# Cross softmax: raw exponentials are transposed, the gate is applied out of PSUM, the reciprocal sums to the output tiles, and a minimum serves as the bias

## The chip, the cores and the metric

The kernel runs on all 8 cores of one Trainium2 chip; each core takes 4 of the 32 batches and runs the same program, and nothing passes between cores. The metric is the device time in microseconds of the slowest core. PE is TensorE, DVE is VectorE, ACT is ScalarE, POOL is GpSimd and SP is SyncE. They run their own queues, each strictly in order, and wait for one another by semaphores.

## What is computed

One decoder layer in three stages, each with a pre-norm and a residual: self-attention over 64 keys chosen for each query, cross-attention to a context of 120 tokens, and a mixture of 8 experts. The change is mainly in the cross-attention, which the reference gives as

```python
logits = jnp.einsum('bhqd,bhkd->bhqk', q, k) / jnp.sqrt(jnp.asarray(dh, q.dtype))
neg = (1.0 - mask.astype(q.dtype)) * -1000000000.0
logits = logits + neg[:, None, :, :]
attn = jax.nn.softmax(logits, axis=-1)
attn = attn * group_prob[:, None, :, :]
out = jnp.einsum('bhqk,bhkd->bhqd', attn, v)
out = out.transpose(0, 2, 1, 3).reshape(query.shape[0], -1, H * dh)
return out @ wo_k + wo_b
```

with 16 heads of width 16, 256 queries and 120 keys. `group_prob` (the gate) is one matrix for all heads. The self-attention has a softmax of its own and a score `sum_h w_h * sigmoid(s_h)` from which the keys are chosen.

## The kernel before

Two stages follow one another: `self_attention` for all four batches, then `cross_and_feed` for all four. In each, a text lists small pieces of work (`SELF_ORDER`, `CROSS_ORDER`), and each engine walks through the same list and takes its own part of every piece. The order in this text is therefore the order in each engine's queue. Names are `c_` for cross-attention, `f_` for the experts, `b_` and `a_` for self-attention. `pipeline` shifts the batches: in one round of `CROSS_ORDER` the `f_` pieces are those of a batch and the `c_` pieces those of the next one (projections of its context `c_ct`, `c_kv` and of its queries `c_xt`, `c_q` still one further). So the cross stage has a first round with `c_` alone, three rounds with both, and a last one with `f_` alone.

PE writes into eight PSUM banks, `psb`. Four belong to the `f_` pieces and four to the `c_` pieces; a class `Fills` deals them out in the order of the list, and a piece can be filled only when the one four fills earlier has been drained.

Within a round the cross softmax goes, for four heads `i` and half of the queries `t` at a time (eight such items):

- `c_l`: PE computes the logits of four heads (L1798, a helper for all projections); DVE adds the mask and takes the maximum (L1665, its result read by a second small instruction), into `lm`, a part of `w_raw`;
- `c_lx`: DVE negates the maxima (L1675);
- `c_e`: ACT takes the exponentials, four instructions with the sums of the rows (L1431);
- `c_r`: DVE inverts four sums (L1682);
- `c_m`: four DVE instructions multiply a head by its inverse sum and by the gate (L1212); for two of the eight items, `POOLED`, POOL does it in two instructions (L1207, L1208);
- `c_p`: PE transposes the four heads (L1867); ACT copies them from PSUM to `ptc` (L1441).

Then `c_o.f` (L1882) multiplies by the values for eight heads, `f` = 0 or 1, `c_ol` splits the result into a high half (ACT, L1451) and a low half (DVE, L1692), `c_w` is the output projection, `c_n2` and `c_x2` the next norm and `c_x3` its transposition. `f_gt` and `f_g2` give the router's logits, `f_rt.0` to `f_rt.19` are its twenty small DVE steps, `f_gu.e` the two first products of an expert (ACT's tanh L1496, DVE's L1744), `f_cb` spreads the routing weights (L1934), `f_h` and `f_hh` make the expert's activations in halves (POOL's low half L1376), and `f_dn` (L1948) is the last product, added by L1783.

In the self stage `a_si` gives the tanh of the selection score (ACT, L503) into an SBUF tile `sig`, `a_sc` sums it over the heads with weights (DVE, L730 and L732), `a_tk` takes the largest; `b_s` masks the logits with a maximum (L805) and negates and scales the maxima (L811), `b_e` takes exponentials (L560).

Of the kernel before, what the change touches and what calls it, by code (L numbers as in the profile page):

```python
# [1086 lines left out]
FINISHED = (NIT - len(POOLED), len(POOLED))


def finisher(i, t):  # L1090


    n = i * T + t
    pooled = n in POOLED
    return int(pooled), sum((m in POOLED) == pooled for m in range(n + 1))
# [18 lines left out]
def cross_and_feed(nc, keep, both, ctxt, gp, mask, out, w2, batches=B):  # L1114
# [6 lines left out]
    with ExitStack() as ctx:  # L1121
# [56 lines left out]
        nmx_ready, exp_done = sem("nmx_ready"), sem("exp_done")  # L1178
        pc_ready = [sem("pc_ready0"), sem("pc_ready1")]
# [13 lines left out]
                   [s for s in stages if s[0] in ("c_ct", "c_kv", "c_xt", "c_q", "c_l", "c_p", "c_o", "c_w", "c_x3")])  # L1193

        def finish(eng, unit, link, k, i, t):
            mine, count = finisher(i, t)
            if mine != int(unit is nc.gpsimd):
                return
# [869 lines left out]
```

## Time and profile before

| | |
|---|---|
| time, median of 3 runs | 474.98 us (474.93 to 501.77) |
| time of the profiled execution | 474.78 us |
| its span, slowest core | 473.0 us (the eight cores: 470.7 to 473.0) |
| granted TensorE clock, mean of a core | 0.946 to 0.964 |
| PE busy | 401.3 us |
| DVE busy | 393.8 us |
| ACT busy | 309.3 us |
| POOL busy | 245.9 us |
| DMA, all queues | 14.07 MB, 30 GB/s mean |

The span counts from the first to the last instruction of a core; the time holds some 1.8 us more. The times of instructions within the execution are counted from the start of the span. The self stage reaches to about 274 us, the cross stage from there to the end. Matmuls overlap one another, so the distance from start to start tells what one costs in a row, and an instruction's own duration is longer.

### The profile page before, as it was taken

Reading aid. Unit: us, or ns where it says so; the run is one execution under the profiler, and the core shown is the slowest. Engines: PE = TensorE matmul, PEld = TensorE weight load, DVE = VectorE, ACT = ScalarE, POOL = GpSimd, SP = SyncE. Lnnn points to the kernel's source line nnn. Section 1 sums busy time; section 2 is a strip of 40 time slices with the busy share of each in tenths; the row PEclk is TensorE's granted clock in tenths of the full one; section 3 lists DMA queues with packets and bytes.
Section 4 is the critical chain, followed back from the end, with each engine's and each line's share of the span. In section 5 each row is a group of like instructions: output and inputs, shape, how many; then the busy total and the mean of one; then the engine's idle time right before and its main releaser. Section 6 shows DMA issues by size and latency. Waiting matters only on the chain. (4 is left out here: it accounts for less than half of the span.)

```text
span 473.0 us, 10118 instructions; the slowest of 8 cores (470.7 to 473.0 us)
## 1 busy us (share of the span) xinstructions
PE 401.3 (85%) x2992; PEld 354.0 (75%) x2992; DVE 393.8 (83%) x1556; ACT 309.3 (65%) x988; POOL 245.9 (52%) x381
## 2 busy tenths in 40 slices
PE   0685998999989999899978965769699969968897
PEld 0584886899877997789866844459679958957796
DVE  3679879997799987978677699788999999899683
ACT  2663799848996499954998717818573675377232
POOL 3144577847878478674788575432254136032204
PEclk9997999999999999999897988779899989998999
DMA  8913000020000300001100040010011000100000
GB/s 214 292 41 59 8 2 3 1 67 1 2 2 1 67 3 1 1 3 26 23 1 1 1 121 13 0 40 14 9 27 33 2 11 12 34 1 2 24 0 24
DMA packets 10401, 14.07 MB, mean 30 GB/s; under 512 B 5004, under 2 KB 8044, under 8 KB 10220
## 3 DMA queue, kind: packets, MB, share of 16 engines
q1 hardware_dynamic: 10348, 13.43, 11.0%
q8 instruction: 25, 0.41, 0.4%
q14 instruction: 28, 0.23, 0.2%
HBM read 11.64 MB, written 1.05 MB: 27 GB/s over the span
## 5 line engine op out<-in xcount | busy, mean ns | idle before, releaser
L380 POOL TENSOR_TENSOR s_sm<-s_sm,s_rinv 128x512 f32<-128x512 f32 x64 | 65.7, 1050 | 18.4 <-DVE s_rinv L818 18.2
L560 ACT ACTIVATE s_sm<-s_sm,s_nm 128x256 f32<-128x256 f32 x128 | 65.4, 568 | 0.4 <-DVE s_nm L811 0.4
L1431 ACT ACTIVATE w_raw<-w_raw,x_nmx 128x120 f32<-128x120 f32 x128 | 48.8, 389 | 10.7 <-DVE x_nmx L1675 10.6
L805 DVE CUSTOM_DVE_ANT_0 s_sm<-s_ps,s_mb 128x256 f32<-128x256 f32 x128 | 47.2, 419 | 5.7 <-PE s_ps L852 3.4
L1376 POOL TENSOR_TENSOR x_hrl<-x_hf,x_hrh 128x256 fp32r<-128x256 f32 x32 | 23.9, 767 | 50.2 <-ACT x_hrh L1488 49.9
L1212 DVE SCALAR_TENSOR_TENSOR w_raw<-w_raw,x_rs,x_gpt 128x120 f32<-128x120 f32 x96 | 45.4, 538 | 0.0
L360 POOL TENSOR_TENSOR s_rs<-front_f,s_t 128x320 f32<-128x320 f32 x32 | 29.0, 906 | 25.7 <-DVE s_t L780 25.0
L574 ACT ACTIVATE s_pt<-s_ps 128x512 f32<-128x512 f32 x64 | 39.3, 654 | 4.0 <-PE s_ps L1040 2.4
L1040 PE MATMUL s_ps<-idn,s_sm 128*128 128x128 f32 x256 | 37.4, 280 | 5.2 <-POOL s_sm L380 3.0
L1798 PE MATMUL x_ps<-x_x2th,wh 128*128 128x256 f32 (+1 forms) x136 | 40.1, 295 | 1.5 <-DVE x_x2tl L1535 1.5
L852 PE MATMUL s_ps<-s_kt,s_qt 128*128 128x256 f32 x256 | 40.0, 300 | 0.9 <-issue 0.9
L1867 PE MATMUL x_ps<-idn,w_raw 128*120 128x128 f32 x128 | 22.6, 315 | 20.0 <-DVE w_raw L1212 19.5
L1798 PE MATMUL x_ps<-x_x2th,wl 128*128 128x256 f32 (+1 forms) x136 | 38.7, 285 | 0.0
L1798 PE MATMUL x_ps<-x_x2tl,wh 128*128 128x256 f32 (+1 forms) x136 | 38.7, 285 | 0.0
L1040 PEld LDWEIGHTS s_ps<-idn,s_sm 128*128 128x128 f32 x256 | 28.4, 142 | 12.1 <-issue 7.1
L852 PEld LDWEIGHTS s_ps<-s_kt,s_qt 128*128 128x128 f32 x256 | 34.8, 199 | 1.8 <-issue 1.4
L852 PE MATMUL s_ps<-wh,xnth 128*128 128x384 f32 (+2 forms) x96 | 34.8, 363 | 1.5 <-DVE xntl L671 1.5
L1867 PEld LDWEIGHTS x_ps<-idn,w_raw 128*120 128x120 f32 x128 | 16.4, 156 | 25.2 <-DVE w_raw L1212 23.0
L852 PE MATMUL s_ps<-s_pt,s_va 128*64 128x256 f32 x256 | 34.2, 395 | 0.0
L1207 POOL TENSOR_TENSOR w_raw<-w_raw,x_rs 128x480 f32<-128x480 f32 x8 | 8.4, 1054 | 47.9 <-DVE x_rs L1682 47.9
L560 ACT ACTIVATION_READ_ACCUMULATOR s_sm<-s_sm,s_nm 128x1 f32 x128 | 33.1, 259 | 0.0
L852 PE MATMUL s_ps<-wl,xnth 128*128 128x384 f32 (+2 forms) x96 | 32.6, 340 | 0.0
(232 smaller groups left out, 1426.9 us busy)
## 6 DMA issues: line engine op xcount, KB each, us to landing
w_raw<-in_w SPq DMA_DIRECT2D x8, 385.0 KB, 5.6
s_sm<-in_w SPq DMA_DIRECT2D x4, 512.0 KB, 9.1
s_pt<-in_w SPq DMA_DIRECT2D x2, 512.0 KB, 9.0
s_g1t<-in_w SPq DMA_DIRECT2D x2, 512.0 KB, 11.2
w_raw<-in_w SPq DMA_DIRECT2D x1, 1024.0 KB, 6.5
x<-in_x SPq DMA_DIRECT2D x1, 768.0 KB, 14.2
x_kbd<-front_r SPq DMA_DIRECT2D x48, 15.0 KB, 1.8
out_dram<-x_ob SPq DMA_DIRECT2D x3, 256.0 KB, 2.7
```

Of the source, the lines that this page charges most:

```text
L360: nc.gpsimd.tensor_tensor(rs[:, t, :], t1[:, t, :], t2[:, t, :], ALU.add).then_inc(summed, 1)
L380: nc.gpsimd.tensor_tensor(two, two, rinv[:, u % DEEP, 2 * j:2 * j + 2].unsqueeze(2) .broadcast_to([P, 2, L]), ALU.mult).then_inc(pr_ready[ ...
L560: ins = nc.scalar.activation(sm[:, u % DEEP, h, :], sm[:, u % DEEP, h, :], ACT.Exp, bias=nm[:, u % DEEP, h:h + 1], scale=SCALE, accum_out= ...
L574: fb.drained(nc.scalar.activation(pt[:, u % 2, :, j * 2 * P:(j + 1) * 2 * P], fb.bank(s)[:, :].rearrange("p (k n) -> p k n", k=T), ACT.Cop ...
L805: ins = nc.vector.tensor_tensor_reduce(out=sm[:, u % DEEP, h, :], in0=fb.bank(s)[:, i * L:(i + 1) * L], in1=mb[:, t, :], scale=1.0, scalar ...
L852: return nc.tensor.matmul(out, lhs, rhs, start=start, stop=stop)
L1040: ins = nc.tensor.transpose(fb.bank(s)[:, o:o + P], sm[:, u % DEEP, 2 * j + i, c * P:(c + 1) * P], idn[:, :])
L1212: ins = unit.scalar_tensor_tensor(lm[:, t, h, :], lm[:, t, h, :], rs[:, t, h:h + 1], gpt[:, t, :], ALU.mult, ALU.mult)
L1376: nc.gpsimd.tensor_tensor(hr["l"][:, e, :], hf[:, e % 4, :], hr["h"][:, e, :].bitcast(F), ALU.subtract)\
L1431: ins = nc.scalar.activation(lm[:, t, h, :], lm[:, t, h, :], ACT.Exp, bias=nmx[:, t, h:h + 1], accum_out=sm[:, t, h:h + 1])
L1798: ins = nc.tensor.matmul(out, lhs(a, c), rhs(b, c), start=(n == 0), stop=(n == last))
L1867: ins = nc.tensor.transpose(fc.bank(s)[0:LC, j * P:(j + 1) * P], lm[:, t, i * HC + j, :], idn[:, :])
```

## The change

In the cross softmax DVE takes the minimum of the negated logits in place of the maximum, so that the result is the bias of the exponential and `c_lx` goes; the exponential gets the scale -1. `c_m` goes, with POOL's share. PE transposes the raw exponentials. `c_p` is drained by DVE, which multiplies with the gate there; the host passes the gate transposed, and it is fetched into `gpt` as 120 rows. The inverse sums are taken once for eight heads (`c_r.f`), each sum repeated for the 16 columns of its head, as two instructions of 128 columns. A new piece `c_rb.f` transposes them (PE) and copies them to `rsb` (ACT). `c_ol` multiplies the output tile by `rsb`, and a new piece `c_oh` rounds it to the high half (ACT) and takes the low half (POOL). `c_w` waits for a new semaphore `ox_ready`.

In the self stage `b_s` does the same with a minimum, scaled, so that its extra instruction goes, and `b_e` waits for the two halves of its logits apart. ACT writes the tanh of `a_si` back into its PSUM bank, DVE reads it from there, and the bank is free only after `a_sc`; the tile `sig` goes.

```diff
 CROSS_ORDER = ordered("""
...
-    f_rt.11 c_l.3.0 c_e.1.0 c_e.1.1 f_gu.3 f_rt.12 c_xb f_gv.2 c_m.0.1 f_rt.13 c_e.2.0 c_kv f_gv.3
-    f_rt.14 f_gu.4 f_rt.15 c_r.1.0 c_lx.2.1 c_p.0.0 f_cp f_rt.16 c_r.1.1 c_r.2.0 c_p.0.1 f_rt.17
-    c_m.1.0 f_rt.18 c_xn c_lx.3.0 f_rt.19 c_l.3.1 f_gu.5 f_gv.4 c_m.1.1 c_e.2.1 c_lx.3.1 c_p.1.0
-    f_cb.0 f_gv.5 f_h.0 c_e.3.0 c_m.2.0 c_r.2.1 f_cb.1 c_p.1.1 f_h.1 c_m.2.1 c_e.3.1 c_r.3.0 w_down
-    c_kb.0 f_h.2 f_hh.0 f_h.3 c_r.3.1 c_m.3.0 f_hh.1 c_m.3.1 f_gu.6 f_cb.2 c_p.2.0 f_hh.2 c_o.0
-    c_ol.0 f_gv.6 c_p.2.1 f_h.4 f_h.5 f_hh.3 f_gu.7 c_p.3.0 c_p.3.1 c_xt c_o.1 f_cb.3 c_ng^ c_ol.1
+    f_rt.11 c_l.3.0 c_e.1.0 c_e.1.1 f_gu.3 f_rt.12 c_xb f_gv.2 f_rt.13 c_e.2.0 c_kv f_gv.3
+    f_rt.14 f_gu.4 f_rt.15 c_p.0.0 f_cp f_rt.16 c_r.0 c_rb.0 c_p.0.1 f_rt.17
+    f_rt.18 c_xn f_rt.19 c_l.3.1 f_gu.5 f_gv.4 c_e.2.1 c_p.1.0
+    f_cb.0 f_gv.5 f_h.0 c_e.3.0 f_cb.1 c_p.1.1 f_h.1 c_e.3.1 w_down
+    c_kb.0 f_h.2 f_hh.0 f_h.3 c_r.1 c_rb.1 f_hh.1 f_gu.6 f_cb.2 c_p.2.0 f_hh.2 c_o.0
+    c_ol.0 c_oh.0 f_gv.6 c_p.2.1 f_h.4 f_h.5 f_hh.3 f_gu.7 c_p.3.0 c_p.3.1 c_xt c_o.1 f_cb.3 c_ng^ c_ol.1 c_oh.1
     f_gv.7 f_hh.4 c_v f_h.6 f_h.7 f_hh.5 c_q.0 c_w f_hh.6 c_n2 f_hh.7 c_x2 c_kb.1 c_q.1 f_dn.0
 """)
...
+        rsb, of = x2n, x2n_norm
...
@@ POOL
+                elif kind == "c_oh":
+                    f, = a
+                    pool.wait_ge(ox_hi, k * CT + f + 1)
+                    nc.gpsimd.tensor_tensor(ox["l"][:, f, :], of[:, f, :], ox["h"][:, f, :].bitcast(F), ALU.subtract)\
+                        .then_inc(ox_ready, 1)
@@ ACT
                     for h in range(i * HC, (i + 1) * HC):
                         ins = nc.scalar.activation(lm[:, t, h, :], lm[:, t, h, :], ACT.Exp,
-                                                   bias=nmx[:, t, h:h + 1], accum_out=sm[:, t, h:h + 1])
+                                                   bias=nmx[:, t, h:h + 1], scale=-1.0, accum_out=sm[:, t, h:h + 1])
...
+                elif kind == "c_rb":
+                    f, = a
                     fc.wait_full(act, s)
...
+                    fc.drained(nc.scalar.activation(rsb[:, f, :], fc.bank(s)[:, 0:L], ACT.Copy), s)
+                elif kind == "c_oh":
...
+                    nc.scalar.activation(ox["h"][:, f, :], of[:, f, :], ACT.Copy).then_inc(ox_hi, 1)
@@ DVE
+                elif kind == "c_r":
+                    f, = a
+                    dve.wait_ge(exp_done, k * NIT + (f + 1) * (HPT // HC) * T)
...
+                    for t in range(T):
+                        ins = nc.vector.reciprocal(rs[:, t, :].rearrange("p (h d) -> p h d", d=DX),
+                                                   sm[:, t, f * HPT:(f + 1) * HPT].unsqueeze(2)
+                                                   .broadcast_to([P, HPT, DX]))
+                    ins.then_inc(rs_ready, 1)
+                elif kind == "c_p":
                     i, t = a
+                    fc.wait_full(dve, s)
+                    dve.wait_ge(gp_in, 16 * (k + 1))
...
+                    fc.drained(nc.vector.tensor_tensor(
+                        ptc[0:LC, i * HC:(i + 1) * HC, t * P:(t + 1) * P],
+                        fc.bank(s)[0:LC, :].rearrange("p (h q) -> p h q", q=P),
+                        gpt[0:LC, t * P:(t + 1) * P].unsqueeze(1).broadcast_to([LC, HC, P]), ALU.mult), s)
                 elif kind == "c_ol":
...
+                    fc.wait_full(dve, o)
+                    fc.wait_drained(dve, ("c_rb", k, f))
...
+                    fc.drained(nc.vector.tensor_tensor(of[:, f, :], fc.bank(o)[:, 0:L], rsb[:, f, :], ALU.mult), o)
@@ PE
                 elif kind == "c_p":
...
-                    pe.wait_ge(pc_ready[mine], k * FINISHED[mine] + count)
+                    pe.wait_ge(exp_done, k * NIT + i * T + t + 1)
...
+                elif kind == "c_rb":
+                    f, = a
+                    pe.wait_ge(rs_ready, k * CT + f + 1)
+                    fc.wait_free(pe, s)
+                    for t in range(T):
+                        ins = nc.tensor.transpose(fc.bank(s)[:, t * P:(t + 1) * P],
+                                                  rs[:, t, :], idn[:, :])
+                    fc.filled(ins, s)
...
@@ self_attention, DVE (a_sc) and ACT (a_si)
-                    fa.wait_drained(dve, ("a_si", k, t, j))
+                    si = ("a_si", k, t, j)
+                    dve.wait_ge(sig_ready, (k * T + t) * HI // 2 + j + 1)
...
-                        ins = nc.scalar.activation(sig[:, j, i, :], fa.bank(s)[:, i * L:(i + 1) * L], ACT.Tanh,
-                                                   bias=half[:, h:h + 1], scale=0.5)
+                        here = fa.bank(s)[:, i * L:(i + 1) * L]
+                        ins = nc.scalar.activation(here, here, ACT.Tanh, bias=half[:, h:h + 1], scale=0.5)
```

## Rows read from the trace of the kernel before

**Rows 1.** The page, part 1: busy time, share, instructions of PE.

```profile
PE 401.3 (85%) x2992; PEld 354.0 (75%) x2992; DVE 393.8 (83%) x1556; ACT 309.3 (65%) x988; POOL 245.9 (52%) x381
```

**Rows 2.** Busy by stretch: length, PE, PEld, DVE, ACT, POOL, clock, DMA, GB/s.

```profile
80.00:140.00 60.00, 58.39 (x464) 51.44 (x464) 53.70 (x204) 48.98 (x155) 42.15 (x64) 1.00 0.06 15
...
320.00:365.00 45.00, 40.04 (x315) 36.21 (x314) 42.31 (x199) 26.82 (x101) 15.25 (x32) 0.96 0.08 21
365.00:410.00 45.00, 40.07 (x309) 35.86 (x310) 42.50 (x192) 26.70 (x101) 14.57 (x20) 0.96 0.06 16
```

**Rows 3.** Waits: engine, line, releaser: us in total, times, longest.

```profile
PE x_ps L1867 <- DVE w_raw L1212: 19.5, 9, 3.8
```

**Rows 4.** Timeline of PE, middle round: start, us, engine, line, operation, idle before.

```profile
375.63 1.09 PE L1867 MATMUL x_ps<-idn,w_raw 128*120 128x128 f32 x8
376.81 0.90 PE L1798 MATMUL x_ps<-x_kbd,front_r 128*128 128x480 f32 x3
377.54 0.28 PE L1798 MATMUL x_ps<-x_x2th,wh 128*128 128x256 f32 x1
...
382.94 1.00 PE L1867 MATMUL x_ps<-idn,w_raw 128*120 128x128 f32 x4 [3.82 <-DVE w_raw L1212]
...
386.38 0.42 PE L1798 MATMUL x_ps<-x_x2th,wh 128*128 128x256 f32 x1
...
404.93 0.65 PE L1810 MATMUL x_ps<-idn,x_x2n_norm 128*128 128x128 f32 x4
```

**Rows 5.** Timeline of PE, the round after that.

```profile
426.13 0.65 PE L1867 MATMUL x_ps<-idn,w_raw 128*120 128x128 f32 x4 [3.05 <-DVE w_raw L1212]
...
428.21 0.56 PE L1798 MATMUL x_ps<-x_x2th,wh 128*128 128x256 f32 x1
```

**Rows 6.** Groups by line and shape: count, busy us, mean ns, idle before.

```profile
L1212 DVE SCALAR_TENSOR_TENSOR w_raw<-w_raw,x_rs,x_gpt 128x120 f32<-128x120 f32 x96 | 45.4, 538 | 0.0
...
L1376 POOL TENSOR_TENSOR x_hrl<-x_hf,x_hrh 128x256 fp32r<-128x256 f32 x32 | 23.9, 767 | 50.2 <-ACT x_hrh L1488 49.9
...
L732 DVE SCALAR_TENSOR_TENSOR front_f<-front_f,s_wt 128x256 f32<-128x256 f32 x24 | 19.0, 790 | 1.4 <-ACT front_f L503 0.6
...
L1744 DVE SCALAR_TENSOR_TENSOR x_gs<-x_sg,x_ps 128x256 f32<-128x256 f32 x32 | 13.2, 412 | 1.3 <-ACT x_sg L1496 1.2
...
L1702 DVE TENSOR_TENSOR x_x2n<-x_ps,x_xb 128x512 f32<-128x512 f32 x4 | 2.7, 686 | 2.0 <-PE x_ps L1798 2.0
```

**Rows 7.** Timeline of DVE, the first full round.

```profile
328.03 2.87 DVE L1212 SCALAR_TENSOR_TENSOR w_raw<-w_raw,x_rs,x_gpt 128x120 f32<-128x120 f32 x4
...
341.29 1.09 DVE L1212 SCALAR_TENSOR_TENSOR w_raw<-w_raw,x_rs,x_gpt 128x120 f32<-128x120 f32 x4
```

**Rows 8.** Timeline of POOL, the first full round.

```profile
328.19 1.00 POOL L1207 TENSOR_TENSOR w_raw<-w_raw,x_rs 128x480 f32<-128x480 f32 x1 [8.19 <-DVE x_rs L1682]
```

**Rows 9.** Reciprocals, one line each: count, ns min/median/max, first and last start, shapes.

```profile
L1587 DVE RECIPROCAL x_wr<-x_ws x4: 152/152/166, 338.1 to 458.4; 128x2 f32<-128x2 f32 x4
...
L1682 DVE RECIPROCAL x_rs<-x_sm x32: 147/172/181, 284.7 to 431.7; 128x4 f32<-128x4 f32 x32
...
L1573 DVE RECIPROCAL x_sc<-x_sc x4: 238/246/248, 321.4 to 451.5; 128x16 f32<-128x16 f32 x4
```

**Rows 10.** Timeline of ACT: first exponentials of two items in a row.

```profile
414.56 0.39 ACT L1431 ACTIVATE w_raw<-w_raw,x_nmx 128x120 f32<-128x120 f32 x1
...
416.07 0.39 ACT L1431 ACTIVATE w_raw<-w_raw,x_nmx 128x120 f32<-128x120 f32 x1
```

**Rows 11.** Busy by stretch, around the stop at 426; the clock is third last.

```profile
419.00:422.00 3.00, 2.09 (x16) 2.00 (x17) 3.00 (x18) 0.50 (x5) 0.47 (x1) 1.00 0.00 0
...
427.00:429.00 2.00, 2.00 (x14) 2.00 (x13) 2.00 (x9) 2.00 (x10) 0.00 (x0) 0.62 0.00 0
429.00:431.00 2.00, 2.00 (x11) 2.00 (x11) 2.00 (x10) 2.00 (x10) 0.00 (x0) 0.53 0.04 8
```

**Rows 12.** Timeline of PE in the first self-attention batch.

```profile
41.70 1.12 PE L914 MATMUL s_ps<-idn,xn 128*128 128x128 f32 x4 [5.88 <-DVE xn L663]
```

More of the change, by code:

```diff
@@ L26 @@
 MASKED = -1e30
-LOWEST = -3.0e38
+HIGHEST = 3.0e38
 TAKEN = -64.0
@@ L276, in _ @@
                 sp.dma_start(w2_raw[:, here], w2[:, here]).then_inc(both.w2_in, 16)
-            sp.wait_ge(sig_used, batches * T * HI // 2)
+            for j in range(HI // 2):
+                fa.wait_drained(sp, ("a_si", batches - 1, T - 1, j))
             sp.wait_ge(mask_made, batches)
@@ L347, in _ @@
                     if k:
-                        pool.wait_ge(sig_used, k * T * HI // 2)
+                        for j in range(HI // 2):
+                            fa.wait_drained(pool, ("a_si", k - 1, T - 1, j))
                     nc.gpsimd.tensor_scalar(wt1[:, t, :], wth[:, t, :], 1.0, None, ALU.add).then_inc(wt_ready, 1)
@@ L1084 @@
 RT = 20
-POOLED = (1, 3)
 NIT = HX // HC * T
[L1087 to L1095, printed above, removed]
-CROSS_ORDER = ordered("""
-    c_norm f_dn.1~ c_x3~ c_l.0.0 c_lx.0.0 c_l.0.1 c_l.1.0 f_rt.0 f_gt f_gu.0 f_rt.1 c_lx.0.1 f_g2
-    f_rt.2 c_e.0.0 c_lx.1.0 f_rt.3 c_l.1.1 f_rt.4 c_ct f_rt.5 f_gv.0 f_rt.6 c_r.0.0 f_gu.1 f_rt.7
-    c_l.2.0 f_rt.8 c_e.0.1 f_gu.2 c_lx.1.1 c_lx.2.0 f_rt.9 f_gv.1 f_rt.10 c_l.2.1 c_r.0.1 c_m.0.0
-    f_rt.11 c_l.3.0 c_e.1.0 c_e.1.1 f_gu.3 f_rt.12 c_xb f_gv.2 c_m.0.1 f_rt.13 c_e.2.0 c_kv f_gv.3
-    f_rt.14 f_gu.4 f_rt.15 c_r.1.0 c_lx.2.1 c_p.0.0 f_cp f_rt.16 c_r.1.1 c_r.2.0 c_p.0.1 f_rt.17
-    c_m.1.0 f_rt.18 c_xn c_lx.3.0 f_rt.19 c_l.3.1 f_gu.5 f_gv.4 c_m.1.1 c_e.2.1 c_lx.3.1 c_p.1.0
-    f_cb.0 f_gv.5 f_h.0 c_e.3.0 c_m.2.0 c_r.2.1 f_cb.1 c_p.1.1 f_h.1 c_m.2.1 c_e.3.1 c_r.3.0 w_down
-    c_kb.0 f_h.2 f_hh.0 f_h.3 c_r.3.1 c_m.3.0 f_hh.1 c_m.3.1 f_gu.6 f_cb.2 c_p.2.0 f_hh.2 c_o.0
-    c_ol.0 f_gv.6 c_p.2.1 f_h.4 f_h.5 f_hh.3 f_gu.7 c_p.3.0 c_p.3.1 c_xt c_o.1 f_cb.3 c_ng^ c_ol.1
+CROSS_ORDER = ordered("""
+    c_norm f_dn.1~ c_x3~ c_l.0.0 c_l.0.1 c_l.1.0 f_rt.0 f_gt f_gu.0 f_rt.1 f_g2
+    f_rt.2 c_e.0.0 f_rt.3 c_l.1.1 f_rt.4 c_ct f_rt.5 f_gv.0 f_rt.6 f_gu.1 f_rt.7
+    c_l.2.0 f_rt.8 c_e.0.1 f_gu.2 f_rt.9 f_gv.1 f_rt.10 c_l.2.1
+    f_rt.11 c_l.3.0 c_e.1.0 c_e.1.1 f_gu.3 f_rt.12 c_xb f_gv.2 f_rt.13 c_e.2.0 c_kv f_gv.3
[4 more added lines that the diff above has]
+    c_ol.0 c_oh.0 f_gv.6 c_p.2.1 f_h.4 f_h.5 f_hh.3 f_gu.7 c_p.3.0 c_p.3.1 c_xt c_o.1 f_cb.3 c_ng^ c_ol.1 c_oh.1
     f_gv.7 f_hh.4 c_v f_h.6 f_h.7 f_hh.5 c_q.0 c_w f_hh.6 c_n2 f_hh.7 c_x2 c_kb.1 c_q.1 f_dn.0
@@ L1192, in cross_and_feed @@
         fc = Fills(psb[4:8], full[4:8], free[4:8],
[L1193 to L1198, printed above, removed]
-            eng.wait_ge(rs_ready, k * NIT + i * T + t + 1)
-            if count == 1:
-                eng.wait_ge(gp_in, 16 * (k + 1))
-            heads = slice(i * HC, (i + 1) * HC)
-            if mine:
-                these = lm[:, t, heads, :]
-                link(unit.tensor_tensor(these, these, rs[:, t, heads].unsqueeze(2).broadcast_to([P, HC, LC]), ALU.mult))
-                ins = unit.tensor_tensor(these, these, gpt[:, t, :].unsqueeze(1).broadcast_to([P, HC, LC]),
-                                         ALU.mult)
-            else:
-                for h in range(i * HC, (i + 1) * HC):
-                    ins = unit.scalar_tensor_tensor(lm[:, t, h, :], lm[:, t, h, :], rs[:, t, h:h + 1], gpt[:, t, :],
-                                                    ALU.mult, ALU.mult)
-            ins.then_inc(pc_ready[mine], 1)
+                   [s for s in stages if s[0] in ("c_ct", "c_kv", "c_xt", "c_q", "c_l", "c_p", "c_rb", "c_o", "c_w", "c_x3")])
         dn_raw = w2_raw[:, n_lm:n_lm + N_W2 - O_DN]
@@ L1885, in _ @@
                 elif kind == "c_w":
-                    for f in range(CT):
-                        fc.wait_drained(pe, ("c_o", k, f))
+                    pe.wait_ge(ox_ready, (k + 1) * CT)
                     fc.wait_free(pe, s)
```

100 lines of the change are left out of this document (41 added, 59 removed).

## The prediction

> **What bounds the kernel now.** I read the page's engine line first [rows 1]. PE is busy for 85% of the span and DVE for 83%, so neither decides alone. The busy time by stretch [rows 2] splits the program. In self-attention (80 to 140 us) PE works 58.4 of 60 us: there DVE's savings are mostly hidden. In the cross stage two neighbouring rounds of 45 us show DVE at 42.3 and 42.5 us and PE at 40.0 and 40.1, so each has little left and the order of their work decides. In the waits [rows 3] PE stands 19.5 us in all before the probability transposes at L1867, released by DVE's L1212, the instruction that this change removes. That is the whole prize on offer.
>
> A round runs so: from `c_x3` up to the matmuls of `f_gu.4` PE works without a gap; then it stops in front of `c_p.1.0` until DVE has multiplied (3.82 us idle at 382.94 [rows 4]); then it goes on to `f_gu.6` at 386.38 and to the next `c_x3` at 404.93, 18.55 us later. I walk this middle round and price the two others that carry both batches like it. Its neighbour [rows 5] shows the same idle (3.05 us).
>
> **The sum is made against the profiled execution**, 474.8 us (span 473.0 and 1.8 around it); the median shown, 475.0, is the same within 0.2. A measurement of this kernel tells about 2%, 9.5 us, from no change.
>
> **What goes from DVE.** The 96 multiplications of L1212 take 45.4 us [rows 6], 11.4 a round. They are dear because POOL multiplies beside them: a four takes 2.87 us while POOL's L1207 runs from 328.19 and 1.09 us without it [rows 7, 8]. The Trainium skill says why ("SBUF — State Buffer", section "Who interferes with whom"): a DVE instruction with two SBUF inputs shares a port with POOL's reads, one with a single SBUF input does not. By that rule the change would take the contention away with the multiplications, and the time would fall as in the first rival below. The negations `c_lx` and eight small reciprocals go too, some 2 us a round. ACT loses eight copies of L1441.
>
> **What DVE gets.** Eight gates `c_p` from PSUM, 120x512: the nearest row is the PSUM plus SBUF addition of 512 columns, 0.69 us [rows 6], about 0.61 from start to start, 4.9 us a round. And four reciprocals `c_r`, each of 128 columns, because every sum is now inverted sixteen times over. No row has this width. 2, 4 and 16 columns take 152, 172 and 246 ns [rows 9], 6 to 7 ns for each further column, so 128 take about 0.95 us, 1.9 for a pair. As a bound below stands a plain 128-column instruction, about 0.27 us (a quarter of the uncontended four of rows 7). I take 0.95, since these rows are the same operation and grow with the width. The Trainium skill has a rule here that speaks against the change ("VectorE: DVE Perf Modes", section "First, the fixed hardware budget"): the reciprocal repeats a divide step eight times. Taken as eight cycles a column at the 0.96 GHz that it gives for VectorE ("Trainium Kernel Development and Optimization", section "NeuronCore Architecture"), 128 columns would be 1.07 us, an estimate, and the sum below would be 1.4 us higher.
>
> DVE's balance is still about 4 us a round to the good (13.4 out, 4.9 and 3.8 in, 0.7 for instruction starts). So I would forecast a gain if the order let it through.
>
> **The added waits.** PE gets `c_rb.0` and `c_rb.1`, two transposes each, about 0.25 us by L1867's eight in 1.09 [rows 4]. They are cheap, but they stand in PE's queue and wait for `c_r`. The walk, in the times of before:
>
> 1. PE ends `f_gu.4` at 375.6 and transposes `c_p.0.0`, 0.5 us, for it no longer waits for DVE. The next item is `c_rb.0`. Before DVE reaches `c_r.0` come: hand-over 0.15, ACT's tanh of `f_gu.4` 0.38, DVE's product 0.34, a routing step 0.08, the gate 0.61, a step 0.08, the pair 1.9, hand-over 0.15; 3.7 in all. `c_rb.0` starts at 379.3, after 3.2 us of idle PE. Behind it wait `c_p.0.1`, `c_l.3.1` and `f_gu.5`.
> 2. These take 0.25, 0.5, 0.73 and 1.42 us: `f_gu.5` is done at 382.2. In ACT's queue its tanh stands ahead of the exponentials `c_e.2.1`, `c_e.3.0` and `c_e.3.1`. Three of them at 1.51 us each (start to start [rows 10]) with 0.4 for tanh and hand-over end at 387.1.
> 3. `c_r.1` needs all eight, so its pair ends at 389.1; `c_rb.1` runs to 389.5, and only then `f_gu.6` starts, behind it in PE's queue. Before, `f_gu.6` started at 386.38 and waited for no exponential. The round is 3.1 us longer here. PE's idle time before `c_rb.1` is 4 to 5 us.
>
> In the stretch behind I let the 18.55 us stand: the wait for the last L1212 goes, and two smaller ones come, 0.6 us of `c_o.1` for the last gate and some 0.4 us of `c_w`, for the low half now goes through DVE, ACT and POOL (0.77 us for 256 columns [rows 6]) instead of ACT and DVE (0.4 us each), with `f_cb.3` and `c_q.0` as cover. If POOL's queue were late, with `f_hh` ahead of it, each `c_w` would cost its 0.77 more, 3 us in all; I keep that for the range. The gap of 4 us that DVE saved lies in these waits. Three rounds: +9.3 us.
>
> **The clock.** After an idle PE of 3.82 us the 16 transposes from 382.94 to `f_gu.6` at 386.38 took 3.44 us; in the next round, from 426.13 to 428.21, they took 2.08 [rows 4, 5]. There the low stretch came later: the granted clock was 1.00 at 419 to 422, 0.62 at 427 to 429 and 0.53 at 429 to 431 [rows 11], about the lower of its two levels, 1.2 GHz, and `f_gu.6` was the sufferer. So a stop like these cost about 1.4 us. Now there are two stops of this length in a round, and my durations are those of the full clock, so 3 x 2 x 1.4 = +8.4. Bounds: nothing, and 1.9 each.
>
> **The first round** has only the cross batch. It loses two contended fours, and gives back two pairs and the same two waits. I take 0, between -4 and +2.
>
> **Self-attention.** `a_sc` reads the tanh from PSUM, so six of its STT fall from 0.79 us to the 0.41 of a PSUM product, and two multiplications by as much; 2.9 us a batch [rows 6]. PE's work covers this except in the first batch, where PE idles 5.88 us for DVE [rows 12]: -2.9. Without that cover it would be 11.6, with it everywhere 0. The dropped `nm` and the earlier `b_e` shorten DVE under a full PE: 0. The banks held until `a_sc` add a wait of PE on `a_si.1.1`, whose buffer `a_sc.0.1` empties just in time: 0, or 1 us a batch.
>
> **Sum.** 474.8 + 9.3 + 8.4 + 0 - 2.9 = 489.6, so 490 us.
>
> **Rivals.** *Faster:* the waits for DVE at L1867 go and nothing takes their place; DVE's 42 of 45 us speak for it. 474.8 - 19.5 + 2 (four rounds of `c_rb`) - 2.9 = 454. It decides where `c_rb.0` finds its reciprocals done when PE gets to it. Against it stands DVE's own order, in which `c_r.0` comes behind the gate of `c_p.0.0`, and this behind `f_gu.4`. Chance 0.12, with all partial gains of over 2%. *Same:* the waits come, but short. With the lower bound of the reciprocal a pair costs 0.55, 1.35 less twice a round: the walk gives +0.4 a round, the first stop falls to 1.9 us, and one slow stretch is left. 474.8 + 1.2 + 4.2 - 2.9 = 477. For it speaks only that no row has 128 columns; or that the clock holds (481). Chance 0.26. *Forecast:* slower by over 2%, 0.62; own range 485 to 499.
>
> The range for 8 in 10 runs from 471 to 499: below it lies the faster case and a little of the same one, above it a late POOL with dear slow stretches. Faster 0.12, same 0.26, slower 0.62.
>
> **What would show it.** Right: reciprocals of 0.9 to 1.2 us; PE idle in front of `c_rb` about 3 us and 4 to 5 us a round, released by `c_r`; contended fours gone, gates near 0.69 us; rounds of 48 to 51 us in place of 45; DVE less busy than before. Wrong: `c_rb` without idle time ahead of it, rounds under 45 us, or a full granted clock behind the stops.

## The result, and the profile after

The change made the kernel slower: 494.05 us median against 475.19, ratio 1.0387, 95% interval 1.0359 to 1.0415. Forecast were 490 us and slower by over 2%. The profiled execution took 492.24 us with a span of 490.2. All ratios here are against the kernel before on the same chip in the same session, where 1% is 4.75 us; executions in which a die ran at a lower clock throughout are left out of them (in the experiment `split_early` this leaves two, too few for an interval).

The page of the kernel after, part 1, to be read beside [rows 1]:

```profile
PE 404.0 (82%) x3008; PEld 358.7 (73%) x3008; DVE 360.9 (74%) x1412; ACT 294.6 (60%) x964; POOL 229.2 (47%) x373
```

DVE lost 33 us of work, POOL 17 and ACT 15; PE is busy for 2.7 us more. With three engines relieved and the fourth nearly unchanged, the 17 us must lie in waits and in what follows from them. The waits of the kernel after (engine, line, releaser: us in total, times, longest):

```profile
PE x_ps L1852 <- DVE w_raw L1649: 31.7, 8, 5.1
PE x_ps L1868 <- DVE x_ptc L1659: 3.6, 4, 1.3
PE x_ps L1777 <- POOL x_oxl L1321: 3.1, 4, 1.2
```

In the changed code L1649 is the reciprocal of `c_r`, L1852 the transposes of `c_rb`, L1845 those of `c_p`, L1659 the gate, L1868 `c_o`. The 19.5 us of [rows 3] are gone. In their place stand 31.7 us in eight waits, two in each of the four rounds that carry a cross batch. PE's timeline of the kernel after has the starts of the rounds (L1789, the first matmuls of `c_x3`), and the middle round, which answers to [rows 4] (start, us, engine, line, operation, idle before):

```profile
310.98 1.11 PE L1789 MATMUL x_ps<-idn,x_x2n_norm 128*128 128x128 f32 x4 [4.28 <-DVE x_x2n_norm L1500]
...
363.83 0.60 PE L1789 MATMUL x_ps<-idn,x_x2n_norm 128*128 128x128 f32 x4
...
382.78 0.69 PE L1852 MATMUL x_ps<-idn,w_raw 128*128 128x128 f32 x2 [2.93 <-DVE w_raw L1649]
...
393.90 0.69 PE L1852 MATMUL x_ps<-idn,w_raw 128*128 128x128 f32 x2 [5.05 <-DVE w_raw L1649]
394.24 0.56 PE L1777 MATMUL x_ps<-x_x2th,wh 128*128 128x256 f32 x1
...
415.20 0.66 PE L1789 MATMUL x_ps<-idn,x_x2n_norm 128*128 128x128 f32 x4
...
463.48 0.60 PE L1789 MATMUL x_ps<-idn,x_x2n_norm 128*128 128x128 f32 x4
```

The three rounds take 52.9, 51.4 and 48.3 us. The kernel before had starts at 313.60, 360.09, 404.93 and 446.15, so 46.5, 44.8 and 41.2: 6.4, 6.5 and 7.1 us more, 20.0 in all. The first of these starts comes 2.6 us earlier than before, and the end follows the last by the same time. 20.0 - 2.6 is the 17.4 us that the profiled executions differ by.

The stretches of the kernel after (length, busy PE, PEld, DVE, ACT, POOL, then clock, DMA share, GB/s), against [rows 2, 11]:

```profile
311.00:364.00 53.00, 43.60 (x314) 39.57 (x315) 39.35 (x173) 23.18 (x94) 12.69 (x29) 0.87 0.05 12
...
382.00:386.00 4.00, 3.22 (x14) 3.01 (x15) 2.33 (x8) 0.38 (x1) 0.00 (x0) 0.57 0.12 26
386.00:388.00 2.00, 2.00 (x20) 2.00 (x19) 1.32 (x11) 0.87 (x4) 0.00 (x0) 1.00 0.00 0
394.00:398.00 4.00, 4.00 (x19) 4.00 (x20) 0.40 (x1) 1.38 (x4) 0.78 (x2) 0.50 0.01 4
398.00:400.00 2.00, 2.00 (x20) 0.96 (x19) 0.71 (x2) 0.00 (x0) 0.67 (x1) 0.65 0.00 0
```

A full round has 39.4 us of DVE work in 53 (before: 42.3 in 45). Behind both stops the granted clock is at or near 0.50, its lower level of 1.2 GHz: 0.57 behind the first, 0.50 behind the second. The new instructions by group (count | busy us, mean ns | idle before):

```profile
L1659 DVE TENSOR_TENSOR x_ptc<-x_ps,x_gpt 120x512 f32<-120x512 f32 x32 | 21.6, 686 | 10.5 <-PE x_ps L1845 10.1 <-DVE front_f L1614 0.2
L1649 DVE RECIPROCAL w_raw<-x_sm 128x128 f32<-128x128 f32 x16 | 14.1, 922 | 3.5 <-ACT w_raw L1404 3.5
...
L735 DVE SCALAR_TENSOR_TENSOR front_f<-s_ps,s_wt,front_f 128x256 f32<-128x256 f32 x24 | 11.6, 483 | 0.9
```

### The profile page after: what moved, and what is told of

Read it like the earlier page. It is cut to its first block and busy times, and to the rows that moved or that the text cites. A ratio compares the mean times of both kernels' runs of the same rounds, so it can differ in the third digit from the quotient of the medians.

```text
span 490.2 us, 9998 instructions; the slowest of 8 cores (487.4 to 490.2 us)
## 1 busy us (share of the span) xinstructions
PE 404.0 (82%) x3008; PEld 358.7 (73%) x3008; DVE 360.9 (74%) x1412; ACT 294.6 (60%) x964; POOL 229.2 (47%) x373
## 5 line engine op out<-in xcount | busy, mean ns | idle before, releaser
L1777 PE MATMUL x_ps<-x_x2th,wh 128*128 128x256 f32 (+1 forms) x136 | 41.4, 305 | 1.5 <-DVE x_x2tl L1507 1.5
L850 PE MATMUL s_ps<-s_kt,s_qt 128*128 128x256 f32 x256 | 38.8, 293 | 2.3 <-ACT s_kt L546 2.2
L1777 PE MATMUL x_ps<-x_x2tl,wh 128*128 128x256 f32 (+1 forms) x136 | 40.3, 296 | 0.0
L1777 PE MATMUL x_ps<-x_x2th,wl 128*128 128x256 f32 (+1 forms) x136 | 40.2, 295 | 0.0
L850 PEld LDWEIGHTS s_ps<-s_kt,s_qt 128*128 128x128 f32 x256 | 33.4, 192 | 3.7 <-ACT s_kt L546 3.2
L562 ACT ACTIVATION_READ_ACCUMULATOR s_sm<-s_sm,s_nm 128x1 f32 x128 | 36.1, 282 | 0.0
L1777 PE MATMUL x_ps<-x_kbd,front_r 128*128 128x480 f32 x96 | 30.0, 454 | 3.5 <-DVE x_kbd L1210 3.5
L391 POOL TENSOR_TENSOR s_otl<-s_on,s_oth 128x256 fp32r<-128x256 f32 x32 | 24.7, 772 | 16.9 <-ACT s_oth L589 16.8
L850 PE MATMUL s_ps<-wh,xntl 128*128 128x384 f32 (+2 forms) x96 | 32.1, 334 | 0.0
L1468 ACT ACTIVATE x_sg<-x_ps 128x256 f32<-128x256 f32 x32 | 12.2, 381 | 32.5 <-PE x_ps L1777 31.0
```

Source lines behind the costliest of these rows:

```text
L391: nc.gpsimd.tensor_tensor(to[1], on[:, u % 2, :, :], to[0].bitcast(F), ALU.subtract)\
L850: return nc.tensor.matmul(out, lhs, rhs, start=start, stop=stop)
L1777: ins = nc.tensor.matmul(out, lhs(a, c), rhs(b, c), start=(n == 0), stop=(n == last))
```

## The experiments

The theory: `c_rb` is cheap, but stands in PE's in-order queue long before its reciprocals can be ready and long before `c_ol` needs its result. Its first wait holds `f_gu.5`, this holds the exponentials, these hold `c_r.1`, and its second wait holds `f_gu.6`. Each stop also drops the clock. The rivals: the waits only show work that is late anyway (DVE, ACT), or the clock costs nothing.

**Moving one or both of the `c_rb`.** Only the hand-written order is edited: `rb0_late` has the move in the first two lines, `rb1_late` that in the last two, `both_late` both.

```diff
-    f_rt.14 f_gu.4 f_rt.15 c_p.0.0 f_cp f_rt.16 c_r.0 c_rb.0 c_p.0.1 f_rt.17
-    f_rt.18 c_xn f_rt.19 c_l.3.1 f_gu.5 f_gv.4 c_e.2.1 c_p.1.0
+    f_rt.14 f_gu.4 f_rt.15 c_p.0.0 f_cp f_rt.16 c_r.0 c_p.0.1 f_rt.17
+    f_rt.18 c_xn f_rt.19 c_l.3.1 f_gu.5 c_rb.0 f_gv.4 c_e.2.1 c_p.1.0
...
-    c_kb.0 f_h.2 f_hh.0 f_h.3 c_r.1 c_rb.1 f_hh.1 f_gu.6 f_cb.2 c_p.2.0 f_hh.2 c_o.0
-    c_ol.0 c_oh.0 f_gv.6 c_p.2.1 f_h.4 f_h.5 f_hh.3 f_gu.7 c_p.3.0 c_p.3.1 c_xt c_o.1 f_cb.3 c_ng^ c_ol.1 c_oh.1
+    c_kb.0 f_h.2 f_hh.0 f_h.3 c_r.1 f_hh.1 f_gu.6 f_cb.2 c_p.2.0 f_hh.2 c_o.0
+    c_ol.0 c_oh.0 f_gv.6 c_p.2.1 f_h.4 f_h.5 f_hh.3 f_gu.7 c_p.3.0 c_p.3.1 c_rb.1 c_xt c_o.1 f_cb.3 c_ng^ c_ol.1 c_oh.1
```

> The changed kernel with c_rb.0 moved in the hand-written order from behind c_r.0 to behind f_gu.5; c_r.0 stays where DVE had it, c_rb.1 stays. Theory (serial chain: c_rb.0's wait holds f_gu.5, this holds the exponentials behind its tanh, these hold c_r.1 and c_rb.1): the stop of 2.93 us in front of c_rb.0 goes, f_gu.5's tanh and all three exponentials come some 3.3 us earlier, and the stop in front of c_rb.1 keeps its length of about 5 us but begins and ends earlier. Each of three rounds is 3 to 4.5 us shorter (the upper end with the low clock behind the first stop gone): 479 to 484 us. Rival (the second stop is set by something that c_rb.0 does not delay, such as DVE's load or the exponentials' own place): PE waits 3 us longer in front of c_rb.1, 7 to 8 us in place of 5, and the time stays at 491 to 494 us.

> The changed kernel with c_rb.1 moved from behind c_r.1, ahead of f_gu.6, to behind c_p.3.1, ahead of c_xt; c_r.1 stays where DVE had it, c_rb.0 stays. Theory (the wait costs because f_gu.6 stands behind it in PE's queue): the 5 us stop goes, f_gu.6 starts right behind c_p.1.1's transposes, c_rb.1 finds its reciprocals done, and each of three rounds is 4 to 6 us shorter: 474 to 480 us. Rival (PE has nothing to do before the exponentials end anyway, so the stop moves to c_p.2.0, c_o.0 or f_gu.7): a stop of 3 to 5 us in front of one of those, and 488 to 493 us.

> The changed kernel with both moves. Theory (the two stops in PE's queue are the whole price of the change): no idle time of PE over 1 us in front of c_rb, the rounds of both batches fall from 48 to 53 us to 41 to 46 us, and the kernel takes 463 to 471 us, faster than the kernel before by over 1%, since its stops before the probability transposes are gone as well. Rival 1 (the order only moves the waits, to c_o, c_ol or the next c_x3): 480 to 490 us. Rival 2 (the two stops overlap in what they cost, so that one move alone has all): the same time as the better of the two single moves.

Measured against before: `rb0_late` 1.0147 (1.0123 to 1.0172), `rb1_late` 1.0086 (1.0055 to 1.0118), `both_late` 0.9829 (0.9803 to 0.9855), 466.6 us. So one move gives back 2.4%, the other 3.0%, and both 5.6%, about the sum of the two: the rival that they overlap in their cost is out, and the one that the waits only move is out but for a part, shown below. PE's timeline of `rb0_late` in the middle round:

```profile
378.81 0.44 PE L1852 MATMUL x_ps<-idn,w_raw 128*128 128x128 f32 x2 [0.43 <-DVE w_raw L1649]
386.36 0.69 PE L1852 MATMUL x_ps<-idn,w_raw 128*128 128x128 f32 x2 [4.47 <-DVE w_raw L1649]
```

With the first stop gone the second has nearly its old length, 4.47 us, and comes 3.6 us earlier in the round (26.5 us behind `c_x3`, which starts at 359.88, against 30.1): the first wait holds the second, as the theory has it; whether by ACT's exponentials or by DVE's own products this run does not tell. The same in `both_late`, with the starts around it:

```profile
353.19 0.60 PE L1789 MATMUL x_ps<-idn,x_x2n_norm 128*128 128x128 f32 x4
...
372.11 0.44 PE L1852 MATMUL x_ps<-idn,w_raw 128*128 128x128 f32 x2 [0.43 <-DVE w_raw L1649]
381.44 0.38 PE L1852 MATMUL x_ps<-idn,w_raw 128*128 128x128 f32 x2
394.91 0.66 PE L1789 MATMUL x_ps<-idn,x_x2n_norm 128*128 128x128 f32 x4
...
424.24 1.93 PE L1868 MATMUL x_ps<-x_ptc,x_vpad 120*32 120x256 f32 x16 [2.43 <-DVE x_ptc L1659]
```

The middle round is 41.7 us, 9.6 shorter than in the kernel after. The last line is what became late next, in the third round: `c_o.1` waits 2.43 us for a gate. In `rb1_late` the same wait is 2.61 us there, and its third full round gained only 0.5 us in place of the 4 to 6 expected, the first two 5.3 each; 3.3 us more come from the round ahead of them, with the cross batch alone.

**The price of the reciprocal.** `cheap` keeps the order and inverts each sum once.

```diff
-  for t in range(T):
-      ins = nc.vector.reciprocal(rs[:, t, :].rearrange(...), sm[:, t, ...].unsqueeze(2).broadcast_to([P, HPT, DX]))
+  link(nc.vector.reciprocal(inv[:, :, :], sm[:, :, f * HPT:(f + 1) * HPT]))
+  ins = nc.vector.tensor_copy(rs.rearrange(...), inv[:, :, :].unsqueeze(3).broadcast_to([P, T, HPT, DX]))
```

> The changed kernel in its own order, with c_r as one reciprocal of the 16 sums (8 heads, 2 row tiles) and one copy that spreads them over 256 columns, in place of two reciprocals of 128 columns (0.92 us each, 1.76 for the pair). Estimate from rows: a reciprocal of 16 columns 0.25 us, a copy of 256 columns at most 0.42, some 0.65 for both, so 1.1 us less per pair. Theory (the pairs lie on the path, and in series): both stops in front of c_rb are 1 to 1.2 us shorter, each of three rounds 2 to 2.4 us shorter, 485 to 487 us. Rival (the price of the reciprocal is hidden, the stops are set by what comes ahead of it): 491 to 494 us.

Measured: 1.0133 (1.0115 to 1.0150), 480.7 us, 12 us less than the kernel after where 6 to 7 were expected. Its groups, PE's timeline of the middle round, and stretches, in this order (L1648 and L1649 are the two new instructions, L1851 is `c_rb`):

```profile
L1649 DVE COPY w_raw<-x_inv 128x256 f32<-128x256 f32 x8 | 2.3, 294 | 0.3
L1648 DVE RECIPROCAL x_inv<-x_sm 128x16 f32<-128x16 f32 x8 | 2.0, 247 | 4.0 <-ACT w_raw L1405 4.0
```

```profile
377.27 0.44 PE L1851 MATMUL x_ps<-idn,w_raw 128*128 128x128 f32 x2 [1.74 <-DVE w_raw L1649]
385.84 0.69 PE L1851 MATMUL x_ps<-idn,w_raw 128*128 128x128 f32 x2 [3.88 <-DVE w_raw L1649]
```

```profile
378.00:382.00 4.00, 3.97 (x33) 3.63 (x31) 3.78 (x18) 1.87 (x10) 0.00 (x0) 1.00 0.10 23
...
386.00:390.00 4.00, 4.00 (x20) 4.00 (x21) 0.42 (x1) 1.38 (x4) 1.20 (x3) 0.50 0.01 4
```

Both stops are 1.2 us shorter, as expected, 2.4 us a round. The rounds are 3.6 us shorter (47.8 for the middle one). The other 1.2 us is the clock: behind the first stop, 1.74 us now, it stays at 1.00, and the two transposes take 0.44 us in place of 0.69. The expectation had left this out.

**The clock by itself.** `busy` gives PE work in the stops that nobody needs.

```diff
+  fc.wait_free(pe, s)
+  for n in range(36 if f else 16):
+      nc.tensor.transpose(fc.bank(s)[:, (2 + n % 2) * P:(3 + n % 2) * P], idn[:, :], idn[:, :])
   pe.wait_ge(rs_ready, k * CT + f + 1)
-  fc.wait_free(pe, s)
```

> The changed kernel in its own order, with extra work for PE in its two stops: ahead of the wait for c_r, 16 transposes of the identity (36 before c_rb.1) into the unused half of c_rb's bank. At 0.12 us each they fill about 2.0 of the 2.93 us and 4.4 of the 5.05 us and produce nothing that is used. Theory (a part of the price is the granted clock, 0.57 for some 3 us behind the first stop and 0.50 for over 4 us behind the second): the clock stays at 1.00 behind both, c_rb takes 0.44 us in place of 0.69, the work behind the stops is 1.2 and 2.2 us shorter, each of three rounds 2.5 to 3.5 us shorter, 481 to 485 us although PE does more. Rival (the clock's fall costs nothing on the path, or does not come from the stop): 491 to 494 us, or longer by what the added transposes delay.

Measured: 1.0168 (1.0142 to 1.0193), 10 us less than the kernel after, with 208 matmuls more (24.0 us by their own durations). Stretches behind the two stops of the middle round in `busy`:

```profile
378.00:382.00 4.00, 3.26 (x26) 3.16 (x27) 3.00 (x14) 0.66 (x2) 0.00 (x0) 1.00 0.10 24
388.00:392.00 4.00, 3.50 (x38) 2.90 (x38) 1.55 (x3) 1.38 (x4) 1.47 (x2) 1.00 0.02 4
```

The clock is full behind both, and PE still goes on only when the reciprocals are there: in the middle round `c_rb.0` starts 18.9 us behind `c_x3` in both kernels. The three rounds are 2.6, 3.9 and 1.4 us shorter. So by this run some 8 of the 20 us that the rounds lost are the clock, the rest the waiting itself.

**What sets the second stop.** `exps_early` lets ACT do two of the three late exponentials while it waits for `c_rb.0`.

```diff
-    f_rt.14 f_gu.4 f_rt.15 c_p.0.0 f_cp f_rt.16 c_r.0 c_rb.0 c_p.0.1 f_rt.17
-    f_rt.18 c_xn f_rt.19 c_l.3.1 f_gu.5 f_gv.4 c_e.2.1 c_p.1.0
-    f_cb.0 f_gv.5 f_h.0 c_e.3.0 f_cb.1 c_p.1.1 f_h.1 c_e.3.1 w_down
+    f_rt.14 f_gu.4 f_rt.15 c_p.0.0 f_cp c_e.2.1 c_e.3.0 f_rt.16 c_r.0 c_rb.0 c_p.0.1 f_rt.17
+    f_rt.18 c_xn f_rt.19 c_l.3.1 f_gu.5 f_gv.4 c_p.1.0
+    f_cb.0 f_gv.5 f_h.0 f_cb.1 c_p.1.1 f_h.1 c_e.3.1 w_down
```

> The changed kernel with c_e.2.1 and c_e.3.0 moved ahead of c_r.0 in the hand-written order, so that ACT computes them in the 3.15 us in which it waits for c_rb.0, and only c_e.3.1 stands behind the tanh of f_gu.5. Theory by the walk: the last exponential ends some 3 us earlier in a round, but DVE's queue has the gate of c_p.1.1 and three products of f_h ahead of c_r.1; these end at 391.16 where the pair started at 392.08, so the pair gains 0.9 us and no more: each of three rounds 0.9 us shorter, 489 to 491 us, and in front of c_r.1 DVE no longer waits for ACT. Rival (ACT's exponentials alone set the second stop, as the prediction had it): the stop in front of c_rb.1 is 3 us shorter, 2 us in place of 5, its slow clock goes too, 478 to 484 us.

Measured: 1.0308 (1.0279 to 1.0337), 489.1 us, 0.8% less than after. The second pair of the middle round in the kernel after, then DVE's timeline and PE's second stop in `exps_early`:

```profile
392.08 1.76 DVE L1649 RECIPROCAL w_raw<-x_sm 128x128 f32<-128x128 f32 x2 [0.92 <-ACT w_raw L1404]
```

```profile
389.99 0.68 DVE L1659 TENSOR_TENSOR x_ptc<-x_ps,x_gpt 120x512 f32<-120x512 f32 x1
390.59 1.08 DVE L1746 TENSOR_TENSOR x_hf<-x_ps,w_raw 128x256 f32<-128x256 f32 x3
391.58 1.75 DVE L1649 RECIPROCAL w_raw<-x_sm 128x128 f32<-128x128 f32 x2
```

```profile
393.39 0.44 PE L1852 MATMUL x_ps<-idn,w_raw 128*128 128x128 f32 x2 [3.71 <-DVE w_raw L1649]
```

In the kernel after, ACT was only 0.92 us later than DVE's own queue. Here three us of ACT's work moved ahead, and the pair starts right behind DVE's products. But it starts no earlier in the round: 28.24 us behind `c_x3` (363.34), 28.25 in the kernel after. Behind the first stop the clock stayed at 0.50 up to 388, so `f_gu.5` and the products that need it came about 1 us later in the round. The middle round is 2.6 us shorter all the same, and all of it lies behind the second stop, where the granted clock was 1.00 this time; the first is 1.0 us shorter, the third 0.8 longer. So ACT's exponentials alone do not set the second stop, and the gain did not come in the way that was expected.

**The self-attention part alone**, on the kernel before.

> The kernel before with the self-attention part of the change alone (tanh left in PSUM and read from there, the negative minimum as bias); the cross stage is that of before. By the prediction only the first batch gains, 2.9 us: 471 to 473 us, ratio 0.992 to 0.996. Rival 1 (PE's work covers the first batch too, or the held banks give it back): 474 to 476 us. Rival 2 (every batch gains): 463 to 466 us.

Its edit is the part of the diff of the change that lies ahead of `RT = 20`, nothing else. Measured: 0.9927 (0.9909 to 0.9945), 3.5 us less. The size is the predicted one, the place is not. PE's transposes of `xn` in `self_only` (four of the groups, the first and the last among them):

```profile
40.46 1.11 PE L913 MATMUL s_ps<-idn,xn 128*128 128x128 f32 x4 [5.28 <-DVE xn L666]
96.28 0.60 PE L913 MATMUL s_ps<-idn,xn 128*128 128x128 f32 x4
152.93 0.60 PE L913 MATMUL s_ps<-idn,xn 128*128 128x128 f32 x4
257.34 0.60 PE L913 MATMUL s_ps<-idn,xn 128*128 128x128 f32 x4
```

The kernel before has them at 41.70, 97.98, 155.08 and 260.96. The lead grows from 1.2 to 1.7, 2.2 and 3.6 us; the medians of the eight cores give 1.1, 1.6, 2.0 and 3.2. In the first batch nothing was to be had from `a_sc`, for there its instructions were fast already in the kernel before:

```profile
27.43 1.53 DVE L732 SCALAR_TENSOR_TENSOR front_f<-front_f,s_wt 128x256 f32<-128x256 f32 x3
29.38 1.62 DVE L732 SCALAR_TENSOR_TENSOR front_f<-front_f,s_wt 128x256 f32<-128x256 f32 x3
```

In `self_only` the same two groups take 1.52 us each.

**A version that beats both.** `late_cheap` is `both_late` with the reciprocal of `cheap`; `late_cheap_exps` has the moved exponentials besides.

> The changed kernel with both c_rb moved and c_r as one reciprocal of 16 columns and a spreading copy. Theory (with both stops gone PE sets the round, 40.7 busy of 41.7 us in the middle one, so DVE's saving is hidden): 463 to 466 us, at most 3 us below the version with the moves alone, most of it from the 2.2 us that PE still waits in the first round. Rival (the shorter c_r still lies on the path and the two remedies add up, 12 us more): 453 to 456 us.

> The version with both moves and the cheap reciprocal, with the two exponentials moved as well. Theory (with nothing of PE behind c_r, the exponentials are off the path; PE is busy for 36 of 38 us in the middle round): 456 to 458 us, no difference. Rival (the gates that c_o waits for, 5.3 us of PE over five waits, are late because of the exponentials): 452 to 455 us.

Measured: 0.9643 (0.9626 to 0.9659), 457.4 us, and 0.9631 (0.9606 to 0.9656), no difference between them. The second was expected. The first was not: 9 us below `both_late`, where at most 3 were. Of that, 5.5 lie in the third round (37.5 us against 43.0). Its stretch in `both_late` behind the wait of 2.43 us shown above, and in `late_cheap`:

```profile
424.00:434.00 10.00, 9.01 (x48) 7.43 (x49) 4.36 (x17) 1.77 (x5) 3.49 (x5) 0.50 0.01 2
```

```profile
418.00:430.00 12.00, 9.47 (x84) 8.48 (x84) 6.99 (x27) 2.24 (x6) 3.51 (x5) 1.00 0.01 1
```

The wait of `c_o.1` is 1.60 us in `late_cheap`; the clock stays at 1.00 behind it, and was at 0.50 for ten us behind the longer one. So 5.5 of the 9 us go with the clock. That the shorter wait is what kept it up is not shown: in the next run a wait of 1.56 us is followed by the low level.

**The low half of `ox`**, on DVE in place of POOL, in `late_cheap`.

```diff
-  pool.wait_ge(ox_hi, k * CT + f + 1)
-  nc.gpsimd.tensor_tensor(ox["l"][:, f, :], of[:, f, :], ox["h"][:, f, :].bitcast(F), ALU.subtract)
...
+  dve.wait_ge(ox_hi, k * CT + f + 1)
+  nc.vector.tensor_tensor(ox["l"][:, f, :], of[:, f, :], ox["h"][:, f, :].bitcast(F), ALU.subtract)
...
```

> The version with both moves and the cheap reciprocal, with the low half of ox computed on DVE in place of POOL. PE waits 5.4 us over four waits for POOL's low half there. Theory (the leg through POOL is on the path at c_w): a DVE instruction of 0.4 us in place of POOL's 0.77, 0.4 to 0.8 us less in each of four rounds, 454 to 456 us. Rival (DVE's queue, which then waits for ACT's copy in this place, gives it back): 457 us or more.

Measured: 0.9799 (0.9765 to 0.9833), 464.8 us, 7.4 slower where 1 to 3 faster was expected. The first of these instructions in DVE's timeline, and what POOL did then:

```profile
295.37 4.52 DVE L1669 TENSOR_TENSOR x_oxl<-x_x2n_norm,x_oxh 128x256 fp32r<-128x256 f32 x1 [0.59 <-ACT x_oxh L1418]
...
304.73 0.43 DVE L1669 TENSOR_TENSOR x_oxl<-x_x2n_norm,x_oxh 128x256 fp32r<-128x256 f32 x1 [0.49 <-ACT x_oxh L1418]
```

```profile
295.11 4.50 POOL L1300 TENSOR_TENSOR wl<-w_raw,wh 128x2048 fp32r<-128x2048 f32 x1 [11.66 <-ACT wh L1359]
```

Alone it takes 0.43 us; beside POOL's `w_down` it lasted until POOL ended. The first full round starts 4.2 us later (312.41 against 308.18), 1.5 of which lie ahead of the cross stage (its first logits start at 275.21 against 273.72). In the third round `c_o.1` waits 2.54 us in place of 1.60, soon behind it the clock is at 0.50 for some 6 us, and the round is 2.9 us longer. The middle round is 1.6 us longer, with `c_o.1` at the low clock behind 1.56 us of waiting; in `both_late` the same wait has the full clock behind it. The line of `late_cheap_low`, then that of `both_late`:

```profile
384.92 1.93 PE L1866 MATMUL x_ps<-x_ptc,x_vpad 120*32 120x256 f32 x16 [1.56 <-DVE x_ptc L1652]
```

```profile
384.07 1.07 PE L1868 MATMUL x_ps<-x_ptc,x_vpad 120*32 120x256 f32 x16 [1.56 <-DVE x_ptc L1659]
```

The two last runs move `w_down` itself, in `late_cheap`: `split_early` from behind `c_e.3.1` to behind `f_g2`, `split_end` to behind `c_q.1`.

```diff
-    f_cb.0 f_gv.5 f_h.0 c_e.3.0 f_cb.1 c_p.1.1 f_h.1 c_e.3.1 w_down
+    f_cb.0 f_gv.5 f_h.0 c_e.3.0 f_cb.1 c_p.1.1 f_h.1 c_e.3.1
...
-    f_gv.7 f_hh.4 c_v f_h.6 f_h.7 f_hh.5 c_q.0 c_w f_hh.6 c_n2 f_hh.7 c_x2 c_kb.1 c_q.1 f_dn.0
+    f_gv.7 f_hh.4 c_v f_h.6 f_h.7 f_hh.5 c_q.0 c_w f_hh.6 c_n2 f_hh.7 c_x2 c_kb.1 c_q.1 w_down f_dn.0
```

> The version with both moves and the cheap reciprocal, with w_down (ACT's copy of the down weights, 1.90 us, and POOL's subtraction of 128x2048, 4.55 us, once) moved from behind c_e.3.1 to behind f_g2 in the first round. There ACT and POOL have nothing else to do and DVE's instructions read PSUM. Theory (this POOL instruction is what the first c_oh.0, x_neg and so c_ol.1 and c_w wait for; DVE's x_neg took 2.38 us beside it where 0.28 us would do): x_neg at 0.28 us, c_ol.1 and c_w 2 to 2.5 us earlier, the first full round starts that much earlier, 454 to 456 us. Rival (the first round's end is set by PE and the norm's chain): 457 to 458 us.

> The same version with w_down moved the other way, to the end of the first round behind c_q.1. Theory (a DVE instruction that has SBUF alone on its input side, or both sides, is held until POOL's long instruction ends, as the subtraction of ox took 4.52 us beside it in place of 0.43): c_w comes 2 to 2.5 us earlier, but POOL's 4.55 us now lie on the norm between c_w and c_x3, single small instructions of this chain show 1 to 4 us, and c_x3 comes at the same time or later: 456 to 460 us. Rival (POOL's instruction costs only those who wait for its result): as for the other move, 454 to 456 us.

`split_early` took 454.4 and 454.9 us in two executions: in line with the theory, without an interval. `split_end`: 0.9676 (0.9654 to 0.9698), 458.9 us. Its DVE and POOL, in the chain of the norm ahead of `c_x3`:

```profile
304.44 0.16 DVE L1688 SCALAR_TENSOR_TENSOR x_nt<-x_rstd 128x2 f32<-128x2 f32 x1
304.64 4.34 DVE L1689 TENSOR_TENSOR x_nt<-x_nt,x_var 128x2 f32<-128x2 f32 x1
309.01 0.16 DVE L1690 SCALAR_TENSOR_TENSOR x_rstd<-x_nt,x_rstd 128x2 f32<-128x2 f32 x1
```

```profile
304.45 4.52 POOL L1300 TENSOR_TENSOR wl<-w_raw,wh 128x2048 fp32r<-128x2048 f32 x1 [4.12 <-ACT wh L1365]
```

An instruction on two columns, 0.16 us elsewhere, took 4.34 us, to the end of POOL's, and `c_x3` waited 8.47 us for the norm in place of the 4.23 in `late_cheap`. What the earlier `c_w` gained is lost again: from the first logits to this `c_x3` it is 35.2 us, in `late_cheap` 34.5, in `split_early` 31.4.

## Why the prediction was right, and where it missed

- **The main step held:** the waits at L1867 go and two others come at `c_rb`, in PE's order. Forecast idle 3.2 us and 4 to 5; measured 2.9, 2.9 and 3.9 before `c_rb.0` in the three rounds, and 5.1 before `c_rb.1` in each. Moving both `c_rb` turns 1.0387 into 0.9829, so these stops are more than the whole loss. The rival "faster" failed where the prediction said it would, at `c_rb.0`; with the reciprocals done in time its 454 us are nearly reached (457.4).
- **The reciprocal:** 0.95 us forecast, 0.92 measured. The Trainium skill's eight-fold repeat ("VectorE: DVE Perf Modes", section "First, the fixed hardware budget") had given an estimate of 1.07; the trace differs, and the measurement decides. The rival "same", 477 us with a pair at 0.55 us, was the right alternative: with the pair at 0.54 the kernel takes 480.7.
- **The walk:** `f_gu.6` starts 30.4 us behind `c_x3` (394.24 against 363.83), 26.3 before (386.38 against 360.09). That is +4.1, and 3.1 for the waits with 1.4 for the first slow stretch had been forecast. But the step in which ACT's exponentials set the second stop was only just true: DVE's own queue ends 0.92 us earlier, which the walk had not followed, and with ACT out of the way the pair came no sooner (`exps_early`). In the third round `f_gu.6` is 6.0 us later than before (29.3 behind `c_x3` against 23.3), as its first stop was 3.9 us; the walk of the middle round did not hold there.
- **The clock was mis-sized by stop:** 1.4 us for each. In the middle round the first cost that: 3.22 us of work at 0.57. Behind the second the stretch of 18.55 us that was left standing [rows 4] took 20.96, +2.4; in `busy` the way from `c_rb.1` to `c_x3` is 2.5 us shorter. So this round has 3.9 us of clock where 2.8 were forecast. The third has only 1.4, and over the three `busy` gives back 7.9, against 8.4 forecast: the sum is near because the misses offset each other. The rounds came out 2.3 us dearer than forecast (20.0 against 9.3 + 8.4).
- **The first round** was put at 0. From its first logits to the next `c_x3` it takes 38.2 us (272.83 to 310.98), before 36.5 (277.15 to 313.60): +1.7, within the bounds.
- **Self-attention failed in its place:** that only the first batch counts is wrong. Its saving there was taken from a mean of 0.79 us, but in that batch `a_sc` already ran at some 0.5. The lead is 1.2 us at the first transposes shown, then grows by 0.5 at each of the next two and by 1.5 up to the last. PE at 58.4 of 60 us [rows 2] was not full cover: with the change it fills 58.87. `a_sc` from PSUM takes 0.48 us, not 0.41. The sum, 2.9 against 3.5 (2.6 to 4.3), came out near by luck.
- **DVE and POOL:** DVE less busy (39.4 us in a round, from 42.3), the gates at 0.686 us with no contended fours: right. PE waits 3.1 us in four waits for the low half through POOL, twice the 0.4 each that was forecast; that is 1.5 us more in all, half of the 3 us that the range had kept for it.
